# Other places for GpSimd's splits and sends, the routing steps and the weighing in a causal attention

**Profiler page.** The page is one execution under the profiler, slowest core; times in us unless marked ns, Lnnn a source line. Parts: engine busy times, 40 slices in busy tenths (PEclk is TensorE's granted clock), DMA queues, the critical chain, the costliest instruction groups (busy, mean ns, idle before and its releaser), DMA issues.

```text
span 1380.8 us, 29960 instructions
## 1 busy us (share of the span) xinstructions
PE 1096.8 (79%) x9736; PEld 851.0 (62%) x9737; DVE 845.0 (61%) x2025; ACT 598.1 (43%) x1599; POOL 819.7 (59%) x1056
## 2 busy tenths in 40 slices
PE   3889989888898735999975888878878761999992
PEld 1455545455455415999962776657757651999992
DVE  2587879677686441333326999999999952332333
ACT  1477767576676522555533122122122110555551
POOL 6655485664844253555546767777777743555551
PEclk9999999899899767999995888677677785999996
DMA  7000000000000026666641000000000005666656
GB/s 256 15 2 10 2 17 15 13 9 18 17 5 13 17 53 161 185 186 185 184 118 31 17 16 9 24 31 8 8 16 8 9 22 125 176 188 181 189 175 183
DMA packets 97894, 99.95 MB, mean 72 GB/s; under 512 B 13696, under 2 KB 67640, under 8 KB 97798
## 3 DMA queue, kind: packets, MB, share of 16 engines
q1 hardware_dynamic: 80390, 78.05, 20.1%
q0 software_dynamic: 9728, 16.95, 3.7%
q10 hardware_dynamic: 7680, 3.70, 1.3%
HBM read 76.36 MB, written 25.41 MB: 74 GB/s over the span
## 4 chain that ended last, share of the span: by engine, by line
PE 47%; DVE 17%; issue 15%; POOL 11%; ACT 4%; DMA 3%; SPq 1%; another core or an unknown queue 1%; POOLq 1%; DVEq 0%; ACTq 0%
PE bank L989 8%; POOL rows_out L779 7%; PE bank L824 6%; PE bank L835 5%; PE bank L1383 5%; PE bank L1344 4%; PE bank L1304 4%; PE bank L1325 3%; PE bank L1299 2%; DVE OS L1087 2%; PE bank L1362 2%; DVE QK L1065 2%; DVE NM L1539 1%; POOL SETTLE L778 1%; DVE VAR L462 1%
## 5 line engine op out<-in xcount | busy, mean ns | idle before, releaser
L800 ACT ACTIVATE QT<-bank,B 128x128 f32<-128x128 f32 x704 | 201.3, 368 | 216.9 <-PE bank L824 200.5
L1482 ACT ACTIVATE PT<-bank 128x512 f32<-128x512 f32 x320 | 189.2, 601 | 100.2 <-PE bank L1325 88.3
L779 POOL DMA_INDIRECT rows_out<-Y,XI x176 | 175.1, 995 | 91.1 <-POOL SETTLE L778 74.5
L824 PE MATMUL bank<-XIT,PT 128*128 128x128 f32 x1408 | 198.0, 285 | 4.9 <-issue 4.8
L835 PE MATMUL bank<-W,QT 128*128 x1408 | 186.4, 275 | 1.3 <-DVE Y L883 1.2
L989 PE MATMUL bank<-PT,IDF 128*128 128x128 f32 x1024 | 180.7, 358 | 4.2 <-DVE PT L1125 4.2
L824 PEld LDWEIGHTS bank<-XIT,PT 128*128 128x128 f32 x1408 | 174.0, 195 | 11.4 <-issue 9.6
L989 PEld LDWEIGHTS bank<-PT,IDF 128*128 128x128 f32 x1024 | 175.2, 271 | 7.8 <-DVE PT L1125 6.1
L835 PEld LDWEIGHTS bank<-W,QT 128*128 128x128 f32 x1408 | 171.1, 192 | 2.1 <-issue 2.0
L936 POOL TENSOR_TENSOR PT<-PT 128x2048 f32<-128x2048 f32 x32 | 153.9, 4810 | 2.5
L878 DVE COPY XIT<-bank 128x128 f32<-128x128 f32 x176 | 51.3, 291 | 167.9 <-PE bank L818 148.1
(11 more groups left out here) (206 smaller groups left out, 2091.9 us busy)
## 6 DMA issues: line engine op xcount, KB each, us to landing
PT<-in_w_dram SPq DMA_DIRECT2D x176, 256.0 KB
XI<-rows_in SPq DMA_DIRECT2D x176, 65.0 KB
W<-in_w2pack_dram SPq DMA_DIRECT2D x4, 1536.0 KB, 13.1
PT<-rows_out SPq DMA_DIRECT2D x24, 256.0 KB, 6.5
rows_out<-Y,XI POOLq DMA_INDIRECT x176
X<-in_h_dram SPq DMA_DIRECT2D x8, 256.0 KB, 4.9
rows_in<-XG,POS POOLq DMA_INDIRECT x128
PT<-rows_out ACTq DMA_DIRECT2D x8, 256.0 KB, 6.0
```

The source lines that it names most:

```text
L779: pool.indirect_dma_start(out=rows_out, out_offset=bass.IndirectOffsetOnAxis(ap=XI_I[:, u, D + 1:D + 2], axis=0), in_=Y[:, u % 4, :], in_o ...
L800: a = act.activation(HT[:, u % 2, c, :], psH[u % 2][:, c * P:(c + 1) * P], ACT.Gelu, bias=B1[:, bass.ds(e * FC + c, 1)])
L824: mm = pe.matmul(psH[u % 2][:, c * P:(c + 1) * P], W1[:, u, c * P:(c + 1) * P], XIT[:, u % 2, :], start=True, stop=True)
L1482: act.activation(PT[:, m % PT_SLOTS, :], psB[m % 2][:, :], ACT.Exp, scale=float(D) ** -0.5).then_inc(exp_done, 1)
```

**Timings so far.**

| what | value |
|---|---|
| median of 3 runs | 1387.18 us (1384.23 to 1388.95) |
| profiled execution's own time | 1382.96 us |
| its span | 1380.8 us |
| busy, share of the span: TensorE | 1096.8 us, 79% |
| VectorE | 845.0 us, 61% |
| ScalarE | 598.1 us, 43% |
| GpSimd | 819.7 us, 59% |

**Computes.**

```python
# x: (8, 512, 128) float32
# causal attention, 16 heads of 8, on the layer norm xn of x
qvk = (xn @ Wqvk).reshape(b, s, 3, 16, 8)
q, v, k = qvk[:, :, 0], qvk[:, :, 1], qvk[:, :, 2]
scores = (einsum('bshi,bthi->bsth', q, k) + mask) / sqrt(128)
x = x + einsum('bsth,bthi->bshi', softmax(scores, axis=2), v).reshape(b, s, 128) @ Wo
# mixture of 24 experts, the two best of each token, on the layer norm of x
gate_scores = layernorm(x) @ gate_w + gate_b
topk_val, topk_idx = lax.top_k(gate_scores, 2)
gates = softmax(topk_val)
x = x + sum over the two experts e of gates * (gelu(xn @ w1[e] + b1[e]) @ w2[e] + b2[e])
# then a second attention (rotary, not causal) and the same mixture again
```

**Modification.** GpSimd's loop over units now begins with the split; the deviation of a group's statistics comes after the split of unit 4g+7 and not at the end of 4g+6; the settle, the keep and the sends stand at the end of an iteration. The eight sends of a group, four in each of units 4g+12 and 4g+13, become three, two and three in units 4g+11, 4g+12 and 4g+13. The routing steps get other places. The weighing goes from step 9 of a unit to step 0 of the next, the transposes of the weighed values from step 0 to 1, the output projection from 2 to 3, its addition from 2 to 4, and the transpose of the next token tile from 4 to 5. What each piece computes is the same. In the second attention the call of the sends is written in the new form, with the same rows in the same order.

```diff
-        STATS_J = {4: 0, 5: 1, 6: 2, 7: 3, 8: 4, 10: 5}
-        NORM_J = {11: 0, 12: 1, 18: 2, 19: 3}
-        NUMBERS_J, TURN_J, COPY_J, SECOND_J, LOGITS_J, EXP_J, RANKS_J = 15, 20, 21, 22, 28, 42, 48
-        TOP_J = {30: 0, 31: 1, 34: 2, 35: 3, 36: 4, 37: 5, 38: 6, 40: 7, 41: 8, 44: 9, 45: 10, 46: 11}
-        ROWS_J = {50: 0, 51: 1, 54: 2, 55: 3}
+        STATS_J = {5: 0, 6: 1, 7: 2, 8: 3, 10: 4, 11: 5}
+        NORM_J = {13: 0, 14: 1, 17: 2, 18: 3}
+        NUMBERS_J, TURN_J, COPY_J, SECOND_J, LOGITS_J, EXP_J, RANKS_J = 15, 20, 21, 22, 23, 35, 36
+        TOP_J = {24: 0, 25: 1, 26: 2, 27: 3, 28: 4, 29: 5, 30: 6, 31: 7, 32: 8, 33: 9, 34: 10, 35: 11}
+        ROWS_J = {37: 0, 38: 1, 40: 2, 41: 3}
+        SENDS = {11: ((0, 0), (0, 1), (1, 0)), 12: ((1, 1), (2, 0)), 13: ((2, 1), (3, 0), (3, 1))}
...
             for u in range(-AHEAD - 1, UNITS + 10):
-                for g in range(GROUPS):
-                    if u == 4 * g + 12:
-                        route_settle(pool, g)
-                        route_keep(pool, g, g % 2, GT * g)
-                    if u in (4 * g + 12, 4 * g + 13):
-                        route_send(pool, g, g % 2, ((0, 1), (2, 3))[u - 4 * g - 12])
                 if unit(u + SPLIT_AHEAD):
                     split_parts(pool, u + SPLIT_AHEAD)
                 for g in range(GROUPS):
+                    if u == 4 * g + 7:
+                        route_deviation(pool, g)
                     if u == max(4 * g - 8, -AHEAD - 1):
                         group_deviation(pool, g, g % 2)
                 if exists(u + AHEAD + 1):
...
                 if 1 <= u <= B2_STEPS * (NE // B2_EXPERTS):
                     split_b2(pool, u - 1)
                 for g in range(GROUPS):
-                    if u == 4 * g + 6:
-                        route_deviation(pool, g)
+                    if u == 4 * g + 11:
+                        route_settle(pool, g)
+                    if u == 4 * g + 12:
+                        route_keep(pool, g, g % 2, GT * g)
+                    if u - 4 * g in SENDS:
+                        route_send(pool, g, g % 2, SENDS[u - 4 * g])
...
-                if k == 0 and u % 4 == 2 and 0 <= (u - 6) // 4 < BATCH:
+                if k == 1 and u % 4 == 2 and 0 <= (u - 6) // 4 < BATCH:
                     wv_transposes((u - 6) // 4)
...
-                if k == 2 and u % 4 == 2 and 0 <= (u - 6) // 4 < BATCH:
-                    out_project((u - 6) // 4)
                 if k == 3 and unit(u + 1):
                     q_transposes(u + 1)
-                if k == 4 and exists(u + AHEAD):
+                if k == 3 and u % 4 == 2 and 0 <= (u - 6) // 4 < BATCH:
+                    out_project((u - 6) // 4)
+                if k == 5 and exists(u + AHEAD):
                     x_transpose(u + AHEAD)
...
-                if k == 0 and u % 4 == 2 and 0 <= (u - 6) // 4 < BATCH:
+                if k == 1 and u % 4 == 2 and 0 <= (u - 6) // 4 < BATCH:
                     wvT_copy((u - 6) // 4)
...
-                if k == 4 and exists(u + AHEAD):
+                if k == 5 and exists(u + AHEAD):
                     xT_copy(u + AHEAD)
...
-                if k == 2 and u % 4 == 2 and 0 <= (u - 6) // 4 < BATCH:
+                if k == 4 and u % 4 == 2 and 0 <= (u - 6) // 4 < BATCH:
                     add_attention((u - 6) // 4)
-                if k == 9 and unit(u - 2):
-                    weigh(u - 2)
+                if k == 0 and unit(u - 3):
+                    weigh(u - 3)
...
-                        if j == 4:
+                        if j == 5:
                             dve.wait_ge(x1_done, g + 1)
```

More of the change, by code:

```diff
@@ L636, in route_settle, with route_send @@
             pool.wait_ge(r_gate, n + 1)
[L638 to L644, removed]
+        def route_send(pool, n, par, rows):
+            for t, k in rows:
+                pool.indirect_dma_start(out=rows_in, in_=XG[:, par, t, k, :], in_offset=None,
+                                        out_offset=bass.IndirectOffsetOnAxis(ap=POS[:, par, t, k:k + 1], axis=0),
+                                        ).then_inc(r_scat[par], 16)
         def expert_tables(dve, ph):
@@ L953, in slot @@
                         pool.tensor_tensor(SETTLE[:, 1:2], ONE[:, :], ONE[:, :], ALU.mult).then_inc(r_settled, 1)
-                    route_send(pool, GROUPS + g - 2, s // GT, ((0, 1), (2, 3))[s % GT - 2])
+                    route_send(pool, GROUPS + g - 2, s // GT, [(2 * (s % GT - 2) + t, k) for t in range(2) for k in range(2)])
             group_deviation(pool, GROUPS, 0)
```

**Forecast.** TensorE was taken as the busy engine in the causal attention, with VectorE's waits at unit borders to gain from. 5.5 + 3.5 + 2 - 3 = 8 us, perhaps 2 more, gave 1377 us, range 1364 to 1389 us.

**Outcome.** Change in run time: +1.0%.

The kernel after takes 1400.01 us (median of ten runs, 1395.36 to 1410.1) beside 1387.23 us for the kernel before: a ratio of 1.0101, 95% interval 1.0076 to 1.0126. It is slower, by about 13 us. Its profiled execution took 1401.67 us with a span of 1399.5 us, 18.7 us over the span of before; the medians are the better size of the loss.

A forecast was written before the change was run, and what follows sets the result against it.

The forecast's parts named there:

- GpSimd is not the limit, so its order is worth almost nothing: In the causal attention GpSimd waits 56.3 us for token tiles; splitting first and spreading sends is worth almost nothing.
- Weighing behind the first maximum saves 5.5 us: At unit borders on VectorE: 0.37 us off each, at most 30 times, 11 us, half counted.
- The transposes of the weighed values lose most of their wait: 3.5 us: On TensorE, one step later: about 1 us less of each 1.45 us wait, 8 times, 7 us, half counted.
- ScalarE's wait for the deviation shrinks: 2 us: ScalarE's 10.2 us in six waits shrinks; since ScalarE is seldom last, a gain of 2 us.
- The compact routing costs 3 us: Twelve routing steps without border gaps, rank matmuls one step behind mask: 0.4 us in each of 8 groups, 3 us lost.
- The way to the other side that the prediction named: Compact routing makes VectorE late at every border; TensorE waits for the mask 1 us or more a step; kernel 1392 us.

**Why the prediction was wrong.**

**The outcome and its cause.** Forecast were 1377 us and a gain of about 10 us; measured were 1400.01 us for 1387.23, 1.01% slower (0.76% to 1.26%). The main cause is that GpSimd's splitting of queries and keys now runs at the border of a unit, beside three short VectorE operations on the row maxima that TensorE's next transposes wait for. Beside GpSimd's splits these instructions waited inside themselves, recorded as running: the 96 of them took 43.0 us for 26.6 before, a cast of 16 columns up to 2.3 us for 0.20 with GpSimd's split held back, and TensorE waited for the last of them 13.4 us for 1.8 between 100 and 440 us. That this overlap is the main cause was shown by adding one wait to the changed kernel, so that a split starts only when these operations are done: they fell to 19.1 us, TensorE's wait for them went, and the kernel ran at 0.9939 (0.9920 to 0.9958) of the kernel before, by the two ratios some 22 us below the changed one. Nothing else that was looked at moved as much: VectorE's other operations stayed long (15.4 us above the kernel before, for 13.3), waits for TensorE's late signals were 17.9 us for 20.4, and TensorE's busy time fell by 2 us.

**"GpSimd is not the limit, so its order is worth almost nothing."** This step failed. The prediction asked whether GpSimd's results come in time, and they do: it even waits longer for the token tile, 105.3 us for 56.3. It did not ask what VectorE does while GpSimd runs. GpSimd's part of the change, alone on the old kernel, stretched the three operations to 38.8 us and cost 0.34% (0.18% to 0.50%). Splitting first and spreading the sends was a term of zero in the sum and should have been a loss.

**"Weighing behind the first maximum saves 5.5 us."** The move took place: in the chain the reciprocal and the product follow the first maximum. But the 0.37 us freed at a border stand against 0.51 us a unit (16.4 us over 32 units) that the operations just ahead of it grew. With the new places of the attention alone on the old kernel there was no gain to find either: 0.27% slower (0.05% to 0.48%), though the three operations took only 30.0 us. The kernel with the added wait, 0.61% below the old one, has the move too, but the three operations are also 7.5 us shorter there than in the old kernel. So no run shows a gain of the move itself.

**"The transposes of the weighed values lose most of their wait: 3.5 us."** They waited 10.0 us for 8.7 between 100 and 440 us. The term was wrong in sign here. With the attention's places alone the wait was 9.3 us, so the later step by itself did not shorten it; with the changed kernel and the added wait on GpSimd it was 5.5 us. A likely reading, not tested further, is that their input, the weighing, now stands behind the three operations in VectorE's order and comes later when these are long. (The sum has a slip: about 1 us, eight times, is 8 us and not 7, which would add half a microsecond.)

**"ScalarE's wait for the deviation shrinks: 2 us."** That wait, 10.2 us before, vanished from the list between 100 and 440 us. The whole kernel was slower all the same, and no run took this wait away alone, so what it is worth was not measured.

**"The compact routing costs 3 us."** Alone on the old kernel it cost 0.10% with an interval of -0.08% to 0.27%: about 1.4 us, and not distinguishable from nothing. The way to the other side that the prediction named had VectorE late at every border because of the routing's operations, with TensorE waiting for their mask. VectorE was late at borders, but TensorE waited for the parts of the row maxima, and these were late by their own length beside GpSimd.

**What stays open.** GpSimd's order, the attention's places and the routing steps alone add up to 0.71% of the 1.01%. Moving the token tile back a step in most units of the changed kernel gave 1.0066 (1.0044 to 1.0088), which overlaps the whole change's interval. How the three parts share the overlap was not settled. The added wait was not tried on the old kernel, so it is not known whether the moved pieces have any part in the 0.61%. Nor is the length of the short operations the only thing that sets the time: with the sends in two batches they took 31.7 us, and the kernel was still at 1.0080 (1.0058 to 1.0102). In that kernel VectorE and ScalarE waited 29.2 us for late signals of TensorE (50 to 540 us), 20.4 in the changed kernel and 23.0 in the kernel before. That could be where its time went, but the same waits took 38.4 us with the attention's places alone, which lost only 0.27%, and 8.7 us with GpSimd's part alone, which lost 0.34%. The two effects were not taken apart, and no sum of them gives the times of all the kernels.

**What to carry to other kernels.**

An engine that has time to spare can still be in the wrong place: before moving GpSimd's work, look at which of VectorE's operations it will run beside, above all the few short ones that another engine waits for. Compare the mean duration of the same instruction in both profiles: here the busy time grew while the count and shapes of the instructions stayed, and that was waiting beside GpSimd, not work. Then ask which of the longer instructions another engine waits for: in the fastest kernel here VectorE's other operations were still 15.4 us longer than in the kernel before. One wait that keeps the two engines apart at the critical place can be worth more than any reordering, here 22 us.

**What was not expected of the hardware.**

VectorE's cast of 128x16 elements took 2.31 us when a split was next in GpSimd's queue, and 0.20 us when that split was held back. It was stretched although its own start lies 0.63 us before the split's recorded start, and it lasted over both of the split's first operations (0.84 and 0.83 us). GpSimd's recorded spans are rough, so the order of the two starts is not certain; but with the split held back, the same cast, 0.35 us into the same send, was not stretched.

Signals of TensorE can come late while rows are sent. Between 50 and 540 us VectorE and ScalarE waited for signals that no instruction's recorded end explains for 23.0 us in all in the kernel before and 20.4 us in the changed one. Some matmul records can be missing, so these sums are rough. One sits in the chain of the kernel after:

```profile
252.78 2.22 another core or an unknown queue
255.02 0.69 DVE NM L1539
```

A batch of three sends had begun at 251.5 us. A batch of two can have a late signal too, here a shorter one. It begins at 268.52 us; the matmul below ends at 269.85 us and ScalarE's exponential, which waits for it, starts at 271.29 us:

```profile
269.64 0.21 PE L1325 MATMUL bank<-RB,LB 64*128 64x128 bf16 x1
...
271.29 1.09 ACT L1482 ACTIVATE PT<-bank 128x512 f32<-128x512 f32 x2 [1.62 <-PE bank L1325]
```

What holds TensorE or its signal there was not tried, and that the sends are the reason is not shown.
